# Matmuls of zeros in TensorE's waits of six local attention layers

## What was changed

Short matmuls of zeros (128 columns, bf16, into banks that are overwritten later) are put ahead of waits: 28 and 18 at the end of the causal attention (there with the identity in place of zeros), 2, 18 and 50 in the entry, 45 ahead of the first scores and of the last layer's scores of phase 22, 8 ahead of two projections of phase 1, 14 ahead of the first projection of each span of layers 1 to 5, and 36, 36 and 16 in the last layer. The memset of `means` gets a semaphore of its own, which the entry's mean waits for in place of the whole setup, and `filler` is cleared first.

```diff
+            def fill_score_bank(times):
+                for _ in range(times):
+                    nc.tensor.matmul(score_bank(KB * HEADS - 1)[:, 0:P], identb[:], identb[:], start=True, stop=True)
...
+                if h == HEADS - 1:
+                    fill_score_bank(28)
                 pe.wait_ge(ots_ready, h + 1)
...
+            fill_score_bank(18)
...
+            def fill(bank, times):
+                for _ in range(times):
+                    nc.tensor.matmul(bank, filler[:, 0:P], filler[:, 0:P], start=True, stop=True)
...
-            pe.wait_ge(setup, 1)
+            pe.wait_ge(means_ready, 1)
             for n, (kind, *args) in STEPS2:
                 if kind == "project":
...
+                    if p == 1 and i >= 2:
+                        fill(turned_bank[:, 0:P], 8)
+                    wait_pair_free(pe, use)
                     if i == 0:
+                        if p == 0 or l and g == 0:
+                            fill(pair_bank(use)[:, 0:P], 50 if p == 0 else 14)
                         if p == 0:
                             pe.wait_ge(tables_in, 16 * TABLE_DMAS)
                         pe.wait_ge(xa_ready, x_count(l, s))
                         wait_weights(pe, qk_in, QK_DMAS, l)
...
-                    wait_pair_free(pe, use)
...
                 elif kind == "squares":
...
+                    if (p, i) == (0, 0):
+                        pe.wait_ge(setup, 1)
...
                 elif kind == "scores":
...
                     if j:
                         pe.wait_ge(lowered, j)
+                    if k == 0:
+                        if p in (0, len(PHASES) - 2):
+                            fill(score_banks[:, 0, 0:P] if p else turned_bank[:, 0:P], 45)
+                        pe.wait_ge(rescaled, tile_no(p, TILES))
...
                 elif kind == "mean":
...
+                    if l is None:
+                        fill(turned_bank[:, 0:P], 2)
+                    else:
                         pe.wait_ge(xb_ready, n["output"])
...
                 elif kind == "variance":
...
+                    if args[0] is None:
+                        fill(turned_bank[:, 0:P], 18)
                     pe.wait_ge(csquare_ready, n["ln"] + 1)
...
                 elif kind == "gate":
...
                         keep_busy(l, ps[:, 0 if w > HALF_BANK else use % 2, 0:2 * BQ], 14)
+                        if l == DEPTH - 1 and s == 0:
+                            fill(pair_bank(use)[:, 0:P], 36)
                         pe.wait_ge(xn_ready, n["ln"] + 1)
...
                 elif kind == "down":
...
                     keep_busy(l, side(n["side"])[:, 0:2 * BQ], 14)
+                    if l == DEPTH - 1:
+                        fill(side(n["side"])[:, 0:P], 36 if s == 0 else 16)
                     pe.wait_ge(hidden_ready, n["gelu"])
...
         def _(v):
             v.nop().then_inc(xn_ready, 1)
-            nc.vector.memset(means[:], 1.0 / DIM)
+            nc.vector.memset(filler[:], 0.0)
+            nc.vector.memset(means[:], 1.0 / DIM).then_inc(means_ready, 1)
...
-            nc.vector.memset(filler[:], 0.0)
```

More of the change, by code:

```diff
@@ L986, in windowed_layers @@
         vo_in, ffn_in = ([sem(f"{n}{u}") for u in range(2)] for n in ("vo_in", "ffn_in"))
+        means_ready = sem("means_ready")
         ones_cleared, half_scored = sem("ones_cleared"), sem("half_scored")
@@ L1014, in left, with pair_bank @@
             return ps[:, 0 if w > HALF_BANK else use % 2, 0:w]
+        def pair_bank(use):
+            if use < TILES:
+                return ps[:, 4 * (use % 2), :]
+            return ps[:, 0 if PAIR_WIDTHS[use] > HALF_BANK else use % 2, :]
         def right(use):
@@ L1236, in _ @@
                     l, s, g = PHASES[p]
+                    c0, cols = tile_cols(p, i)
+                    use = n["pair"]
+                    quad = (QUADS * g + i // 2) * P
+                    if p == 1 and i >= 2:
+                        fill(turned_bank[:, 0:P], 8)
+                    wait_pair_free(pe, use)
                     if i == 0:
+                        if p == 0 or l and g == 0:
+                            fill(pair_bank(use)[:, 0:P], 50 if p == 0 else 14)
                         if p == 0:
@@ L1241, in _ @@
                         wait_weights(pe, qk_in, QK_DMAS, l)
-                    c0, cols = tile_cols(p, i)
-                    use = n["pair"]
-                    quad = (QUADS * g + i // 2) * P
-                    wait_pair_free(pe, use)
                     for f in range(2):
@@ L1272, in _ @@
                         pe.wait_ge(masks_ready, 1)
-                    if k == 0:
-                        pe.wait_ge(rescaled, tile_no(p, TILES))
                     if j:
                         pe.wait_ge(lowered, j)
+                    if k == 0:
+                        if p in (0, len(PHASES) - 2):
+                            fill(score_banks[:, 0, 0:P] if p else turned_bank[:, 0:P], 45)
+                        pe.wait_ge(rescaled, tile_no(p, TILES))
                     banks = score_banks.rearrange("p r (d b k) -> p r b d k", d=QUADS, b=2)
@@ L1338, in _ @@
                     keep_busy(l, side(n["side"])[:, 0:2 * BQ], 6)
-                    if l is not None:
+                    if l is None:
+                        fill(turned_bank[:, 0:P], 2)
+                    else:
                         pe.wait_ge(xb_ready, n["output"])
```

## The computation

```python
def attn_layer(x, Wqkv, qs, ksc, Wo):           # local attention, window 32
    q, k, v = split_heads(x @ Wqkv)             # 16 heads of 64
    q, k = l2norm(q) * qs, l2norm(k) * ksc      # then rotary with xpos scales
    return local_attention(q, k, v) @ Wo
def ffn_layer(x, g, bln, W1, b1, W2, b2):
    a, gate = split(layernorm(x, g, bln) @ W1 + b1)
    return a * gelu(gate) @ W2 + b2

x = x + ga * causal_attention(layernorm(x) * (1 + ca) + sa)     # 2048 x 128, 16 heads
h = layernorm(x) * (1 + cb) + sb                                # the entry of the local layers
for i in range(6):
    h = attn_layer(shift_tokens(h), ...) + h
    h = ffn_layer(shift_tokens(h), ...) + h
x = x + gb * h
```

## Baseline

| | before |
|---|---|
| time, median of 3 runs | 1171.91 us (1162.08 to 1216.71) |
| profiled execution | 1166.57 us, span of the slowest core 1164.8 us |
| spans of the eight cores | 1154.2 to 1164.8 us |
| mean granted TensorE clock, by core | 0.900 to 0.910 |
| TensorE matmul busy | 997.3 us, 86% |
| VectorE busy | 776.7 us, 67% |
| ScalarE busy | 524.3 us, 45% |
| GpSimd busy | 471.9 us, 41% |

### One profiled run, no edit

How to read it: one execution, slowest core, us unless ns; L and a number is a source line. 1 busy time by engine, 2 the same in 40 slices (tenths; PEclk the granted TensorE clock), 3 DMA queues, 4 the chain that set the end, 5 groups by cost and what they waited for, 6 DMA issues and landing times. The chain is left out here.

```text
span 1164.8 us, 17782 instructions; the slowest of 8 cores (1154.2 to 1164.8 us)
## 1 busy us (share of the span) xinstructions
PE 997.3 (86%) x6246; PEld 670.0 (58%) x6246; DVE 776.7 (67%) x1132; ACT 524.3 (45%) x984; POOL 471.9 (41%) x406
## 2 busy tenths in 40 slices
PE   6649889988998899976888999899899898888796
PEld 3325445544654455534665677676776776775675
DVE  2756785678566867644763687578886886873483
ACT  3414344434443444432542456455655565653352
POOL 1204664366437634644431254334534433431130
PEclk9969999999998999986885799899998998986699
DMA  7165116311631163305000004000400400400000
GB/s 201 28 147 107 28 36 141 77 28 40 138 68 28 41 133 78 66 30 124 1 2 1 1 1 92 1 1 1 92 1 1 91 2 1 92 2 1 1 1 5
DMA packets 79303, 56.18 MB, mean 48 GB/s; under 512 B 56976, under 2 KB 66286, under 8 KB 76782
## 3 DMA queue, kind: packets, MB, share of 16 engines
q1 hardware_dynamic: 79216, 55.05, 21.6%
HBM read 23.44 MB, written 0.13 MB: 20 GB/s over the span
## 5 line engine op out<-in xcount | busy, mean ns | idle before, releaser
L426 ACT ACTIVATE pt<-ps 128x460 f32<-128x460 f32 (+3 forms) x256 | 129.6, 520 | 214.6 <-PE ps L559 138.8
L352 POOL TENSOR_TENSOR keysum<-pt,keysum 128x460 f32<-128x460 f32 (+3 forms) x148 | 167.8, 1134 | 112.7 <-ACT pt L426 103.2
L673 DVE TENSOR_REDUCE mpart<-ps 128x1 f32<-128x1024 f32 (+3 forms) x128 | 140.1, 1117 | 81.7 <-PE ps L533 74.9
L1138 POOL TENSOR_TENSOR probs<-probs,rden_l 96x1024 f32<-96x1024 f32 (+4 forms) x50 | 88.6, 1772 | 237.6 <-DVE rden_l L1447 237.5
L1129 POOL TENSOR_TENSOR rot<-parts 128x384 f32<-128x384 f32 (+6 forms) x96 | 103.2, 1080 | 153.4 <-DVE parts L1416 153.0
L558 PE MATMUL ps<-qx,kx 128*128 128x460 f32 (+3 forms) x256 | 115.3, 450 | 18.4 <-ACT qm L444 9.9
L1290 PE MATMUL ps<-qk 32*96 32x128 f32 (+4 forms) x1600 | 120.8, 298 | 0.0
L577 PE MATMUL ps<-pt,vv 128*64 128x460 f32 (+3 forms) x512 | 114.2, 559 | 0.0
L1247 PE MATMUL ps<-xa,shared_a 128*128 128x224 f32 (+12 forms) x384 | 91.8, 376 | 22.8 <-DVE xa L1398 7.1
L533 PE MATMUL ps<-kx,qx 128*128 128x512 f32 (+3 forms) x256 | 88.9, 433 | 25.9 <-DMA km<-shared_a 9.8
L1290 PEld LDWEIGHTS ps<-qk 32*96 32x96 f32 (+4 forms) x1600 | 97.4, 171 | 19.8 <-issue 11.2
(11 more groups left out here) (154 smaller groups left out, 1775.1 us busy)
## 6 DMA issues: line engine op xcount, KB each, us to landing
kx<-shared_a SPq DMA_DIRECT2D x24, 256.0 KB, 3.1
kx<-shared_b SPq DMA_DIRECT2D x24, 256.0 KB, 3.4
km<-shared_a SPq DMA_DIRECT2D x24, 256.0 KB, 4.0
shared_a<-in_Wqkv SPq DMA_DIRECT2D x24, 256.0 KB, 5.7
qx<-shared_c SPq DMA_DIRECT2D x64, 64.0 KB, 2.9
wv_l<-in_Wqkv SPq DMA_DIRECT2D x6, 512.0 KB, 6.5
wo_l<-in_Wo SPq DMA_DIRECT2D x6, 512.0 KB, 6.2
qm<-shared_c SPq DMA_DIRECT2D x32, 64.0 KB, 3.1
```

Of the source, the lines that this page charges most:

```text
L352: nc.gpsimd.tensor_tensor(out, new, old, ALU.mult if first else ALU.add).then_inc(summed[False], 1)
L426: nc.scalar.activation(pt[:, (KB * n + kb) % PT_BUFFERS, q], score_bank(x)[:, q], ACT.Exp, scale=DH ** -0.5).then_inc(pt_ready, 1)
L673: nc.vector.tensor_reduce(mpart[:, h % 2, i, k:k + 1], slot(n)[:, 0:k1 - k0], AX.X, ALU.max)\
L1138: nc.gpsimd.tensor_tensor(buf, buf, rden[0:queries, j % 2, :].unsqueeze(2) .to_broadcast([queries, HEADS_AT_ONCE, keys]), ALU.mult).then_i ...
```

## A guess before measuring

TensorE was taken to bound most of the local layers, at full and half clock. 25 us gained less 3 lost gave about 22 us off some 1168 us: likeliest 1147 us, range 1125 to 1169.

## On the chip

The kernel now needs 0.56% less time.

The changed kernel takes 1163.56 us (median of 20 runs), the kernel before 1170.39 us in as many; the ratio is 0.9944, with a 95% interval of 0.9928 to 0.9959. By the ratio that is 6.5 us, or 0.56%, where 22 us were forecast.

The account below looks back on a forecast made before the run.

Parts of the forecast that it names:

- The cost in the last layer: Last layer: 36 zeros ahead of the gate cost about 2 us, 36 before the down projection up to 1 us.
- Entry and layer 0: Entry: about 2, about 4 and 2 us gained; layer 0: some 4, another 4 and 3 us from shorter half-clock stretches.
- the 2 us that were counted for the memset: Entry: the mean's matmul waited 3.09 us for a memset it doesn't need; about 2 us go.
- two stretches that were counted on: Layer 0 half-clock stretches: from 585 to 597 us, 4 us gained; the long one after 617 us, 3 us for its shifting.
- New layers: Short half-clock stretches near 695, 745, 890 and 975 us: half of them removed, 3 us each, 6 us gained.
- the forecast's other way: Clock falls at other waits instead and fillers ahead of ready operands delay TensorE: time near 1176 us; no separate chance given.

## Afterwards

### Why the forecast was too high

The change was forecast to save 22 us (25 gained, 3 lost) and saved 6.5. The direction, the filling of waits and the halved matmuls of the entry were right; three sizes and one assumption were not.

**Main cause of the small gain.** The gains were about half of what was counted, and the zeros in the last layer gave half of them back. With the last layer's 36, 36 and 16 zeros taken out alone the kernel took 1157.7 us, 12.7 us under the 1170.4 us before; the whole change took 1163.6 us. So the change gains 12.7 us where 25 were counted, and pays 5.9 us where 3 were counted. By the ratios it is 13.3 and 6.8 us, the first between 10.1 and 16.7 us as only four runs were made of that kernel; the three parts of the second that the timelines show add up to 5.9 us.

**The cost in the last layer (counted 3 us, measured 5.9).** That 36 zeros ahead of the gate delay it by about 2 us was right: the time from the scores of the last but one block to those of the last grew from 8.57 to 10.60 us. The 36 ahead of the down projection were put at up to 1 us, and cost 2.0: they delay the down projection, VectorE takes the last block's sum only behind it, and the last division by GpSimd comes 2.04 us later (14.68 us from the scores to the transposes behind it, in place of 12.64). The third part had not been thought of: the tail behind the last scores, all at full clock before on seven of eight cores, got 4.8 us of half clock on every core, and from the last transposes to the end core 4 took 21.65 us in place of 19.83. The 16 zeros ahead of the last down projection fit: 0.37 us of idle time remained.

**Entry and layer 0 (counted 19 us, measured 9.7).** With the entry's and layer 0's fillers alone the kernel took 1160.7 us, 9.7 us under the kernel before. From the attention's last denominators to the first scores 4.0 us were gained, not 8. The mean's matmul starts 2.2 us earlier on core 4, the 2 us that were counted for the memset that it no longer waits for; that they agree is in part luck, as 1.0 us of it came with the attention's last output matmuls at full clock (1.81 us in place of 2.79). The means took 1.02 and 1.07 us in place of 1.97. But VectorE's subtraction then waits 0.76 us for GpSimd's memsets, and VectorE wrote the projection's input in 2.4 us on five of the eight cores and in 1.6 us on three, where it had taken 1.07 us on all. It now does so while GpSimd still works on the tables, and did so after that before; that this is the reason is not shown. On the five cores the projection starts 1.3 us later than on the three, and the clock fell once more in it: it took 2.7 to 3.0 us there and 1.97 where the clock held.

In layer 0 the mean of the cores gained 5.7 us of the 11 counted, and kept 42 of its 60 us of half clock. On core 4 two stretches that were counted on stayed: 10.2 us from 581 us on (10.3 from 585 us before), behind a wait of 2.07 us of the transposes for ScalarE's copy of the transposed probabilities, and 37.6 us from 612 us on (37.5 before), behind waits of 0.53 and 1.45 us at the same place in the list. No filler stands at these waits.

**New layers (counted 6 us).** Taking the falls of the clock one by one was the wrong assumption. The same wait of the same code is followed by a fall on some cores and not on others, and where one fall is missing others come behind it. The zeros ahead of layer 3 removed a stretch of 3.4 us on most cores and saved 1 us, and layers 3 and 4 went from 86.0 and 85.5 us on most cores to 88.6 and 90.2 us on all: each then fell twice, at waits that have no filler. With these 14 zeros alone in the kernel before, all eight cores took 88.6 and 90.2 us; with them alone taken out of the changed kernel, five cores went back to 86.0 and 84.4 us and the kernel took 1159.3 us. It is the missing stretch that goes with the longer layers, and not the zeros themselves: in the profiles of all six kernels every core that had no half clock in layer 2 took 88.6 and 90.2 us, also the five cores (one in the kernel before, four with the entry's and layer 0's fillers alone) that have no zeros there. So the forecast's other way, that the clock falls at other waits instead, came true in these layers.

Over layers 2 to 4 the fillers of the new layers gained nothing: 264.7 us with the entry's and layer 0's fillers alone, 265.4 us with those of the new layers added. Behind these layers one stage is shorter with them, layer 5 (79.3 to 75.8 us); zeros stand there ahead of a projection and 45 ahead of scores, and which of them did it is not shown. The times of those two kernels (1160.7 and 1157.7 us, five and four runs) are too near for their intervals to tell them apart.

**The slowest core.** The forecast was made on core 4, the slowest, as if its stages were those of the kernel. Of identical instructions in layers 2 to 5 the cores took 335.5 to 345.9 us before, and the time of the kernel is that of whichever core fell at the costliest places. With the one filler of layer 3 added to the kernel before, the mean span of the cores over the runs grew by 2.6 us, while the time went from 1170.4 to 1168.4 us: a loss on the mean core need not be one on the slowest.

**What an us of half clock is worth.** The kernel without the last layer's 36s spends 44 us less at half clock behind the attention than the kernel before (121.2 against 165.3, mean of the cores), and is 12.3 us faster there: 0.28 us for each. The Trainium skill, "TensorE: Matmul & The Clock Gate", section "Terms", takes the penalty to be the slow time times one minus the granted share, at half clock half of it; by it the 44 us would be an estimated 22 us. The measurement decides, but 0.28 is an average over stages, with the zeros' own time and the mean's earlier start in it. In the entry 19.4 us less half clock came with 4.0 us (0.21 for each, and part of the 4.0 is the memset's). In layers 2 to 5, with identical instructions on the cores of one run, 31 us more went with 13.5 us (0.44), nearer to the half. That the rest is hidden by waits for VectorE, ScalarE and GpSimd is argued from the idle times of TensorE in the entry and not measured.

What stays open: how many microseconds of the slowest core layers 3 and 4 cost. On the mean span of the cores the two runs agree on the direction, 4.3 us less with the filler taken out of the changed kernel and 2.6 us more with it put into the kernel before; on the time of the slowest they differ, 4 us and none. Nor was the change tried with both the last layer's zeros and layer 3's filler out, or with the semaphore of the memset alone.

### What to carry to other kernels

Put a filler only ahead of a wait that the timeline shows to be longer than the filler, on the core and at the clock where it will run: 36 zeros ahead of a ready operand cost 2.0 us each time, and their delay reaches other engines through the order of their lists. Don't add up falls of the clock as if each could be removed by itself: the next ones come at other waits, so judge a filler by stage times on all cores and by the slowest of them. Test groups of fillers apart, since one that harms hides behind those that help.

### What the hardware showed that was not expected

Identical code on eight cores of one run differed by 13.5 us over four layers (335.6 us with 44 us at half clock, 349.1 us with 75), and the cores took stage times from a short list: layer 3 took 86.0 or 88.6 us on every core of six profiles. The Trainium skill, "TensorE: Matmul & The Clock Gate", section "What's actually happening", says that the same kernel meets the clock's gate at another phase in each run and so measures different numbers of slow matmuls. The traces agree in so far as the same code had different amounts of half clock on the cores of one run; that the phase is the reason no run here shows. They add that in a long dependent chain such a difference goes on for layers: a core without half clock in layer 2 took 88.6 us in layer 3 and 90.2 us in layer 4 each time.

A filler of zeros can lengthen the stages behind it without delaying any matmul where it stands: with 0.95 us of zeros in a wait that still had 0.70 us to run, the next two layers took 178.8 us on all cores in place of 171.5 us on most.
